# Graph layers on a binary adjacency matrix: both half marks of a piece made before the drain and the expansion

## The edit

In step s of a row block, VectorE makes the second half mark of step s+2 right behind the first; it stood behind `drain`, `save_pack` and `expand` before. Nothing else differs.

```diff
                     n = J * STEPS + s
                     if n + 2 < ALL:
                         mark(J, s + 2, 0)
+                        mark(J, s + 2, 1)
                     if J > 0 and 1 <= s <= TB // 2:
                         drain(J - 1, 2 * s - 2, 2, USE["pair", J - 1, s - 1])
                     if n + 1 < ALL:
                         ...
                         save_pack(J + 1, 0, nxt) if over else save_pack(J, s + 1, nxt)
                         dve.wait_ge(pack_saved, n + 2)
                         expand(J + 1 if over else J, nxt, (s + 1) % 2, n if n > 0 else None)
-                    if n + 2 < ALL:
-                        mark(J, s + 2, 1)
                     if J == 0 and s < STEPS - 2:
                         split_x(s // 2 + 1, s % 2 == 0)
```

## What the kernel has to compute

```python
def L0(X, adj, W, b):
    deg = clip(sum(adj, axis=1, keepdims=True) + 1.0, 1.0, None)
    h = (adj @ X + X) / deg
    out = relu(concatenate([X, h], axis=1) @ W + b)
    return out / maximum(norm(out, axis=1, keepdims=True), 1e-12)

def L1(x, adj, W):
    for k in range(2):
        x = tanh(concatenate([adj @ x, x], axis=1) @ W[k])
    return x

x = layernorm(x + L0(x, adj, W0, b0))
out = layernorm(x + L1(x, adj, W1))
```

## Baseline

| | |
|---|---|
| median of 3 runs | 1240.25 us (1239.77 to 1241.11) |
| the profiled execution's own time | 1241.46 us, span 1239.7 us |
| TensorE matmul busy | 1147.5 us (93%) |
| VectorE busy | 974.1 us (79%) |
| ScalarE busy | 899.5 us (73%) |
| chain that ended last | TensorE 69%, VectorE 14%, DMA 9%, issue 4% |
| TensorE's pack waits for VectorE's marks | 32.8 us in 0 to 90 us, 25.8 us in 90 to 360 us |
| one step's 32 pack matmuls in the timeline | 1.10 us |

### Profiler output for the unedited kernel

The page is one execution under the profiler, slowest core; times in us unless marked ns, Lnnn a source line. Parts: engine busy times, 40 slices in busy tenths (PEclk is TensorE's granted clock), DMA queues, the critical chain, the costliest instruction groups (busy, mean ns, idle before and its releaser), DMA issues.

```text
span 1239.7 us, 26190 instructions
## 1 busy us (share of the span) xinstructions
PE 1147.5 (93%) x9846; PEld 766.3 (62%) x9846; DVE 974.1 (79%) x2614; ACT 899.5 (73%) x1302; POOL 82.6 (7%) x79
## 2 busy tenths in 40 slices
PE   3779889989899999999999999899999999999996
PEld 2445445546445445445455555788888888888775
DVE  6888998898987987887788777795655455878896
ACT  6788898788878778668668754685555546877884
POOL 1000110010100100000000002000000000011121
PEclk9999999999999999999999999899999999999999
DMA  9999999999999999999899960000000000000000
GB/s 352 381 388 384 407 407 376 385 409 380 393 371 369 349 379 366 359 351 369 323 366 342 336 240 1 1 1 1 1 1 1 1 1 1 1 9 10 18 18 19
DMA packets 87888, 274.68 MB, mean 222 GB/s; under 512 B 22224, under 2 KB 22224, under 8 KB 87760
## 3 DMA queue, kind: packets, MB, share of 16 engines
q1 hardware_dynamic: 86720, 272.70, 58.8%
q10 hardware_dynamic: 1040, 0.26, 0.1%
HBM read 270.84 MB, written 2.10 MB: 220 GB/s over the span
## 4 chain that ended last, share of the span: by engine, by line
PE 69%; DVE 14%; DMA 9%; issue 4%; POOL 2%; ACT 2%; DVEq 0%; POOLq 0%; SPq 0%; ACTq 0%
PE acc L904 27%; PE acc L707 10%; DMA raw<-in_adj 9%; PE acc L716 9%; PE acc L710 8%; PE ps_pack L699 7%; DVE marks L985 5%; DVE planes L1003 3%; PE ps_pack L866 2%; PE ps_pack L864 2%; PE ps_epi L764 2%; DVE packed L990 2%; ACT twos L505 1%; POOL root L640 1%; PE ps_epi L844 1%
## 5 line engine op out<-in xcount | busy, mean ns | idle before, releaser
L505 ACT ACTIVATE twos<-raw 128x1024 uint8<-128x1024 uint32 x512 | 536.5, 1050 | 131.0 <-DMA raw<-in_adj 130.8
L985 DVE TENSOR_SCALAR marks<-raw 128x2048 uint8<-128x2048 f32 x256 | 310.3, 1223 | 20.8 <-DMA raw<-in_adj 20.0
L707 PE MATMUL acc<-planes,feats 128*128 128x512 fp8e4 x1024 | 311.6, 383 | 0.0
L552 ACT ACTIVATE wide<-twos 128x2048 fp32r<-128x2048 fp8e4 x114 | 215.8, 1915 | 108.6 <-PE acc L904 94.3
L699 PE MATMUL ps_pack<-pow,marks 128*128 128x64 bf16 x4096 | 143.5, 194 | 70.7 <-DVE marks L985 70.7
L699 PEld LDWEIGHTS ps_pack<-pow,marks 128*128 128x128 fp8e4 x4096 | 132.3, 99 | 109.0 <-issue 109.0
L1230 DVE TENSOR_SCALAR wide<-twos 128x2048 fp32r<-128x2048 uint8 x114 | 139.9, 1227 | 68.8 <-PE acc L904 68.1
L710 PE MATMUL acc<-planes,feats 128*128 128x512 fp8e4 x464 | 175.8, 379 | 0.0
L1003 DVE TENSOR_SCALAR planes<-packed 128x128 uint32<-128x128 uint32 x1024 | 150.9, 222 | 22.6 <-DVE packed L990 22.0
L707 PEld LDWEIGHTS acc<-planes,feats 128*128 128x128 bf16 x1024 | 96.3, 99 | 100.6 <-issue 4.8
L990 DVE TENSOR_SCALAR_CACHE_REDUCE packed<-ps_pack 128x512 uint8<-128x512 f32 x128 | 88.2, 689 | 56.4 <-PE ps_pack L699 56.0
(11 more groups left out here) (167 smaller groups left out, 1365.4 us busy)
## 6 DMA issues: line engine op xcount, KB each, us to landing
raw<-in_adj SPq DMA_DIRECT2D x256, 1024.0 KB, 7.8
zpart<-in_x SPq DMA_DIRECT2D x7, 256.0 KB, 10.2
out<-result SPq DMA_DIRECT2D x7, 256.0 KB, 2.6
zpart<-in_x ACTq DMA_DIRECT2D x1, 256.0 KB, 9.2
out<-result SPq DMA_DIRECT2D x2, 128.0 KB, 2.2
w_own<-in_L_gnn_W SPq DMA_DIRECT2D x8, 16.0 KB, 8.2
w_a<-in_L_gnn_W SPq DMA_DIRECT2D x2, 16.0 KB, 7.6
w_y<-in_L_gnn_W SPq DMA_DIRECT2D x2, 16.0 KB, 8.1
```

The lines of the kernel that those rows point to most:

```text
L505: ins = act.activation(signs[:, u % 2, q * BLK:(q + 1) * BLK], words.bitcast(U32), ACT.Sign, accum_out=nonzero[:, tile:tile + 1, I])
L552: act.activation(out_ap, twos_of(u).bitcast(F8), ACT.Abs).then_inc(low_ready, 1)
L707: pe.matmul(acc[0][:, h, :], part(I, XHI, P)[:, a, :], planes[:, h, a, :], start=start and a == 0, stop=False, skip_group_check=True)
L985: dve.tensor_scalar(out_ap.bitcast(U8), raw[:, u, :], 1.0, 64.0, ALU.is_equal, ALU.mult).then_inc(marked, 1)
```

## Forecast, written ahead of the run

Stage 1 was taken as bound by full DMA engines early, and by nearly full DMA engines with TensorE almost always busy later. Gains of about 7 us late and 2 us early gave 1240.3 - 9 = 1231 us, range 1221 to 1242 us.

## Timing with the edit

Change in run time: -0.70%.

| | before | changed |
|---|---|---|
| median | 1240.03 us (4 runs, 1239.77 to 1241.11) | 1232.34 us (4 runs, 1231.41 to 1232.70) |
| ratio | | 0.9930, 95% interval 0.9918 to 0.9943 |
| profiled execution: time, span | 1241.46, 1239.7 us | 1232.57, 1230.8 us |

By the medians 7.7 us are gained. The ratios of this document are the record's comparison with runs of the kernel before beside them; the quotient of two medians can differ from them by up to 0.12% (here 0.9938), inside their intervals. Stage 2 has no part in it: from VectorE's last saved pack to the end of the span it is 492.6 us in the trace of before (747.1 to 1239.7) and 493.0 us in that of after (737.8 to 1230.8).

A forecast was written before the change was run, and what follows sets the result against it.

The forecast's parts named there:

- late gain: Stage 1, 360 to 720 us: of TensorE's 14.8 us of waits for marks, about 7 us gained, part returning as transfer waits.
- The mechanism: Stage 1 steps without y products: TensorE's pack stops waiting for the second mark, moved 1.2 us ahead into VectorE's idle wait.
- One sum: VectorE in stage 1: expansion ends about 2.5 us (0.69 + 8 x 0.22) after its pack.
- The refill: Stage 1 raw buffers: the second pair's buffer comes free earlier, though ScalarE's count usually frees it last; no size given.
- The early half: Stage 1, 90 to 360 us, DMA engines full: of TensorE's 25.8 us of waits, about 2 us gained.
- The stated danger: Stage 1: VectorE blocks on the second transfer, delaying planes 0.5 us in one step of four; about 1256 us; slower 0.17.

## Review

### Why the prediction was right: a late gain larger than said, an early loss that was not foreseen

The kernel's first stage streams a 256 MB matrix in 8 row blocks (0 to 7) of 16 steps, each step in two half pieces that land in raw buffers. VectorE marks both halves, TensorE packs them, VectorE saves the pack and expands it to bit planes, and TensorE multiplies the planes. ScalarE counts each half too; a raw buffer is filled again when it is marked and counted. VectorE marks two steps ahead. The change puts the second mark of a step ahead of saving and expanding the pack before. The prediction was 1231 us (1221 to 1242 us) and the kernel takes 1232.3 us (1240.0 before, ratio 0.9930, interval 0.9918 to 0.9943). Main cause: TensorE's pack needs both marks and no longer waits for a second mark that stands behind about 2 us of saving and expanding. In 360 to 720 us its 14.8 us of waits for marks became 4.1 us of all waits together. TensorE limits that part of the stage, so it shows in the time.

- **The mechanism held.** With the new order in row blocks 3 to 7 alone the kernel took 1227.7 us (0.9903); in blocks 0 to 2 alone 1244.2 us (1.0024). With both marks behind the expansion it took 1275.9 us, and the pack's waits for marks rose from 70.7 to 101.0 us over the whole kernel. One sum was off: the forecast had 0.69 + 8 x 0.22, about 2.5 us, for saving and expanding, but the eight expansions overlap, and both together take 2.05 us in the traces.

- **The late gain was undersized.** About 7 us of 14.8 us were counted as won, since a part was to return as waits for late transfers. The new order in blocks 3 to 7 alone won 12.0 us (0.97% of 1240). Those waits did come, 14.8 us on VectorE in 360 to 720 us where there had been 0.2 us, but they took the place of waits for TensorE's packs (37.4 down to 24.9 us), and TensorE was still at its products meanwhile.

- **The refill was waved off, and it probably counts.** The prediction had ScalarE's count usually free a buffer last. For the second buffer of a step in blocks 3 to 7 it was the other way: VectorE's mark was last for 67 of 80 in the trace of before, and for 24 with the change. With the refill of the second buffer held back to about its old moment, in blocks 3 to 7, the gain was 0.75% instead of 0.97%; so some three quarters of the late gain is the pack alone, and the rest probably the refill (the intervals just overlap). Held back in all blocks, with the new order everywhere, the kernel took 1239.4 us and was 11.1 us behind the kernel before at the start of block 4, where the new order without the hold was 3.1 us behind.

- **The early half has the wrong sign.** Of its 25.8 us of waits 2 us were to be won; instead 3 us were lost (the new order in blocks 0 to 2 alone: 1.0024). The fault was to price a TensorE wait in a part that the DMA engines pace (share 1.01 in 270 to 360 us of the kernel before). The waits hardly shrank either: in 90 to 360 us 25.8 us for marks became 23.2 us in all, 12.7 us of them for the pack before to be saved and 4.4 us for planes.

- **The stated danger was the right mechanism and a fifth of the size.** VectorE does block on the second transfer with a finished pack behind it: its waits for transfers ahead of marks in 90 to 360 us rose from 4.5 to 13.9 us, and over blocks 1 to 3 it began to save a pack 2.28 us after the pack's end on average, where it was 0.55 us. The forecast priced that at 16 us over the time of before (0.5 us in one step of four); the net loss in blocks 0 to 2 was 3 us. The place where it costs is the turn of a block. The products lag the transfers more, ScalarE waits longer for the last ones before it copies the sums (8.2 us became 11.9 us in 90 to 360 us; 1.62 became 2.83 us at the start of block 2) and counts the landed buffers late. In blocks 0 to 2 its count is the last reader of all 46 second buffers, so the transfers behind it are held back. With ScalarE's copies one count later, the kernel with the new order everywhere took 1226.0 us and that with the new order in blocks 3 to 7 took 1226.0 us: the early loss is gone, as far as intervals of about 2 us on either side can tell. With later copies and the old order it took 1240.3 us, as before. The lag is not made in a block's last steps: with the old order in steps 13, 14, 15 and 0 the time stayed at 1233.1 us. Which steps decide is open.

So 1231 us was hit in part by luck: two errors nearly cancel, 5 us too little in the late blocks and 5 us too much in the early ones. On one point the Trainium skill's page "Perfetto Trace Analysis", section "Optimization Strategies", says that when the matmul engine idles for other engines one should work on those that block the critical path; this trace agrees for the late half (TensorE 85.75 us busy of 90 before, 88.68 after, and the time fell). In the early half the same cure lost 3 us: there TensorE's idle time was not what set the pace. The Trainium skill's page "TensorE: Matmul & The Clock Gate" has VectorE and ScalarE run strictly first in, first out ("Engine queue depths"); this trace agrees: a pack that was done at 212.1 us was saved only at 214.69 us, behind a mark that had waited for its transfer until 212.8 us.

### What to carry to other kernels

Before an engine's wait is priced, ask in each stretch what paces it: here the same reordering won 12 us where TensorE paced the stage and lost 3 us where the DMA engines did, and making it only in the first kind of stretch (1227.7 us) or shortening the wait that turned it into a loss (1226.0 us) beat making it everywhere. Where an engine works in order, putting an instruction that waits for a transfer ahead of others pays only if the consumers of those others have slack. A change that alone is worth nothing (the later copies, 1240.3 us) can be worth 6 us behind another one, because it removes what the first has made critical.

### What the runs showed that I had not expected

- Two changes add up to more than their parts: the new order 0.9930, the later copies 1.0005, both 0.9894.
- An added wait in front of every second transfer cost 8 us up to block 4 against the changed kernel, and only 1.6 us from block 4 to block 7, at a DMA share of 0.98 to 1.00 there. Why it costs so little there is not shown.
- Both marks behind the expansion cost 35 us; one of the two marks behind it (the kernel before) costs 7.7 us against none.
